# One-head attentions without spread queries, a smoothing sum on two engines, and key masks one step earlier

### What is the reference?

```python
h = concat([tok_ref(x, W, b),          # 64 tokens from each image: Haar wavelet maps, resized to 8x8
            txt_ref(x_txt, emb)], 1)   # 128 tokens: rows of emb smoothed with 5 taps (0.1, 0.2, 0.4, 0.2, 0.1)
h = h + attn0(layernorm(h))            # one head of 64: softmax(q k^T) v
h = h + ffn0(layernorm(h))
h = h + attn1(layernorm(h)); h = h + ffn1(layernorm(h))
h = h + attn2(layernorm(h))            # one head of 64, as attn0
h = h + ffn2(layernorm(h))
h = h + attn3(layernorm(h))            # four heads of 16
h = h + ffn3(layernorm(h))
```

### What does the change do?

Three parts. First, the smoothing: the first 3072 of the 6272 columns are summed on TensorE, as five matmuls per bank with a scaled identity, and copied out by ScalarE; VectorE sums the rest. The table is loaded and stored in two pieces, the second weight pack is loaded after the table is stored and not before, the loops are unrolled, and the gathers take their indices from the tokens' own tile into a buffer for all eight groups. Second, the one-head attentions score straight from the normed tokens: for each sample two matmuls over 64 rows (128 and 64 queries); the spread copies are gone, and the order of rows in the turned probabilities follows. Third, in the heads attention the last two key masks are both made in step 4.

```diff
@@ embedding
+        wide, banks = (ROWS + TAPS - 1) * D, 6
+        near = banks * 512
...
-            sp.dma_start(rows_of[:, :], table).then_inc(table_loaded, 16)
+            sp.dma_start(rows_of[:, 0:near + (TAPS - 1) * D], table[:, 0:near + (TAPS - 1) * D]).then_inc(near_loaded, 16)
             load(sp, 0, 0)
+            sp.wait_ge(near_kept, banks)
+            sp.dma_start(smooth.rearrange("(p r) d -> p (r d)", p=P)[:, 0:near], smoothed[:, 0:near]).then_inc(near_stored, 16)
             sp.wait_ge(summed, TAPS)
-            sp.dma_start(smooth.rearrange("(p r) d -> p (r d)", p=P), smoothed[:, :]).then_inc(table_stored, 16)
+            sp.dma_start(smooth.rearrange("(p r) d -> p (r d)", p=P)[:, near:ROWS * D],
+                         smoothed[:, near:ROWS * D]).then_inc(table_stored, 16)
+            sp.dma_start(weights_b, pack_b).then_inc(loaded_b, 16)
...
-                    nc.gpsimd.tensor_copy(index[:, u, :], chip.tokens[:, bass.ds(k * group, group)]).then_inc(indexed, 1)
-                    pool.wait_ge(indexed, k + 1)
...
+            for k in range(lanes_all):
+                for j in range(group):
+                    nc.gpsimd.indirect_dma_start(
+                        text[:, k, j, :], None, smooth,
+                        bass.IndirectOffsetOnAxis(ap=chip.tokens[:, k * group + j:k * group + j + 1], axis=0),
+                    ).then_inc(fetched[k], 16)
...
+            for n in range(banks):
+                for tap, weight in enumerate(TAP_WEIGHTS):
+                    at = tap * D + n * 512
+                    last = nc.tensor.matmul(chip.psum[:, n, :], scaled[:, weights.index(weight), :], rows_of[:, at:at + 512],
+                                            start=(tap == 0), stop=(tap == TAPS - 1))
+                last.then_inc(near_done, 1)
+            pe.wait_ge(near_kept, banks)
             loop(pe, body)
...
+            act.dma_start(rows_of[:, near + (TAPS - 1) * D:wide], table[:, near + (TAPS - 1) * D:wide]).then_inc(far_loaded, 16)
...
+                if first(it):
+                    for n in range(banks):
+                        act.wait_ge(near_done, n + 1)
+                        nc.scalar.activation(smoothed[:, n * 512:(n + 1) * 512], chip.psum[:, n, :],
+                                             ACT.Copy).then_inc(near_kept, 1)
...
-                row = rows_of[:, tap * D:(tap + ROWS) * D]
+                row = rows_of[:, tap * D + near:(tap + ROWS) * D]
@@ attention (both one-head stages)
             def score(u, q):
-                pe.wait_ge(xb_ready, q + 1)
                 pe.wait_ge(ym_ready, q + 1)
...
-                for c in range(3):
+                for first, count in ((0, P), (P, T - P)):
                     for pair in range(2):
-                        last = nc.tensor.matmul(scores_of(u)[:, c, pair, :],
-                                                xb[:, u, 3 * pair + c, :, :].rearrange("p b t -> p (b t)"),
-                                                ym[:, u, pair * T:(pair + 1) * T], start=True, stop=True)
+                        at = pair * T
+                        for b in range(2):
+                            half = slice(64 * b, 64 * b + 64)
+                            out = scores_of(u)[:, b, pair, :] if first == 0 else scores_of(u)[half, 2, pair, :]
+                            last = nc.tensor.matmul(out, xn[half, u, at + first:at + first + count],
+                                                    ym[half, u, at:at + T], start=True, stop=True)
...
-                        last = nc.tensor.transpose(chip.psum[:, 3 * u + s, c * P:(c + 1) * P], probs, ident)
+                        turned = chip.psum[:, 3 * u + s, 0:QN].rearrange("p (b t) -> p b t", b=2)
+                        out = turned[:, c, 0:P] if c < 2 else turned[:, :, P:T]
+                        last = nc.tensor.transpose(out, probs, ident)
...
-            def spread_queries(u, q):
-                pool.wait_ge(xn_ready, q + 1)
...
-                for b in range(2):
-                    half = slice(64 * b, 64 * b + 64)
-                    last = nc.gpsimd.tensor_copy(xb[half, u, :, b, :],
-                                                 xn[half, u, :].rearrange("p (c t) -> p c t", t=64))
-                last.then_inc(xb_ready, 1)
@@ heads_attention
-                    for h in {3: (0, 1), 4: (2,), 5: (3,)}.get(s, ()):
+                    for h in {3: (0, 1), 4: (2, 3)}.get(s, ()):
@@ build
-                    sp.dma_start(weights_b[:, :], pack_b).then_inc(loaded_b, 16)
```

More of the change, by code:

```diff
@@ L108, in loop, with embedding @@
                 body(it)
-def embedding(chip, images, table, smooth):
+def embedding(chip, images, table, smooth, weights_b, pack_b, loaded_b):
     nc, op, ident = chip.nc, chip.operand, chip.operand["ident_a"]
@@ L134, in embedding @@
         maps = sb("maps", [P, 2, 2, 2, 4, side])
[L135 to L139, removed]
+        wide, banks = (ROWS + TAPS - 1) * D, 6
+        near = banks * 512
+        table_sbuf = sb("table", [P, wide + ROWS * D])
+        rows_of, smoothed = table_sbuf[:, 0:wide], table_sbuf[:, wide:wide + ROWS * D]
+        lanes_all = chip.quads // 4
+        text = table_sbuf[:, 0:lanes_all * group * D].rearrange("p (k j d) -> p k j d", k=lanes_all, j=group)
+        weights = sorted(set(TAP_WEIGHTS))
+        scaled = sb("scaled", [P, len(weights), P])
+        scaled_ready, near_done, near_kept, near_stored, pool_passed = (
+            sem("scaled_ready"), sem("near_done"), sem("near_kept"), sem("near_stored"), sem("pool_passed"))
         loaded = [sem(f"loaded_{s}") for s in range(4)]
-        fetched = [sem(f"fetched_{u}") for u in range(2)]
+        fetched = [sem(f"fetched_{k}") for k in range(lanes_all)]
         rows_done, by_row_act, by_row_dve = sem("rows_done"), sem("by_row_act"), sem("by_row_dve")
@@ L146, in embedding @@
         summed, text_turned = sem("summed"), sem("text_turned")
-        table_loaded, table_stored = sem("table_loaded"), sem("table_stored")
+        near_loaded, far_loaded, table_stored = sem("near_loaded"), sem("far_loaded"), sem("table_stored")
         text_act, text_dve = sem("text_act"), sem("text_dve")
@@ L155, in loop @@
         def loop(eng, body):
[L156 to L159, removed]
+            for it in range(chip.quads // 8):
+                body(it)
         def pairs_of(k):
@@ L175, in _ @@
         def _(sp):
-            sp.dma_start(rows_of[:, :], table).then_inc(table_loaded, 16)
+            sp.dma_start(rows_of[:, 0:near + (TAPS - 1) * D], table[:, 0:near + (TAPS - 1) * D]).then_inc(near_loaded, 16)
             load(sp, 0, 0)
+            sp.wait_ge(near_kept, banks)
+            sp.dma_start(smooth.rearrange("(p r) d -> p (r d)", p=P)[:, 0:near], smoothed[:, 0:near]).then_inc(near_stored, 16)
             sp.wait_ge(summed, TAPS)
-            sp.dma_start(smooth.rearrange("(p r) d -> p (r d)", p=P), smoothed[:, :]).then_inc(table_stored, 16)
-            with sp.Fori(1, chip.quads // 8) as it:
+            sp.dma_start(smooth.rearrange("(p r) d -> p (r d)", p=P)[:, near:ROWS * D],
+                         smoothed[:, near:ROWS * D]).then_inc(table_stored, 16)
+            sp.dma_start(weights_b, pack_b).then_inc(loaded_b, 16)
+            for it in range(1, chip.quads // 8):
                 load(sp, it, 0)
@@ L184, in _ @@
         def _(pool):
[L185 to L190, removed]
-                    nc.gpsimd.tensor_copy(index[:, u, :], chip.tokens[:, bass.ds(k * group, group)]).then_inc(indexed, 1)
-                    pool.wait_ge(indexed, k + 1)
[L193 to L198, removed]
+            pool.wait_ge(near_stored, 16)
             pool.wait_ge(table_stored, 16)
             pool.sem_inc(pool_passed, 1)
-            loop(pool, body)
+            for k in range(lanes_all):
[4 more added lines that the diff above has]
+                    ).then_inc(fetched[k], 16)
         @block.tensor
@@ L252, in body @@
                 for u, k in lanes:
-                    pe.wait_ge(fetched[u], 16 * group * (it + 1))
+                    pe.wait_ge(fetched[k], 16 * group)
                     for g in range(8):
                         last = nc.tensor.transpose(chip.bank(u, g // 4)[:, g % 4 * TT:(g % 4 + 1) * TT],
-                                                   text[:, u, 2 * g:2 * g + 2, :].rearrange("p b d -> p (b d)"), ident)
+                                                   text[:, k, 2 * g:2 * g + 2, :].rearrange("p b d -> p (b d)"), ident)
                     last.then_inc(text_turned, 1)
+            pe.wait_ge(scaled_ready, len(weights))
+            pe.wait_ge(near_loaded, 16)
+            for n in range(banks):
[5 more added lines that the diff above has]
+            pe.wait_ge(near_kept, banks)
             loop(pe, body)
@@ L302, in body @@
                                           chip.bank(u, 1).rearrange("p (g t) -> p g t", t=TT)).then_inc(text_dve, 1)
-            dve.wait_ge(table_loaded, 16)
```

(51 more changed lines are left out.)

### What did one profiled run look like?

One profiled execution on the slowest core, in us unless ns is written; L12 is line 12 of the kernel. 1 busy time (PEld: TensorE's weight loads), 2 busy tenths in 40 slices (PEclk: granted clock), 3 DMA queues, 4 the chain that ended last, 5 costly groups with the idle time before them and its releaser, 6 DMA issues. The chain is left out here.

```text
span 3894.6 us, 63379 instructions
## 1 busy us (share of the span) xinstructions
PE 3460.1 (89%) x20332; PEld 1778.1 (46%) x20332; DVE 2113.7 (54%) x5231; ACT 2232.0 (57%) x6319; POOL 620.4 (16%) x948
## 2 busy tenths in 40 slices
PE   2469989999999998997999989999788889988998
PEld 1237734444444444664447743333344444444444
DVE  3137745555555553553447755555477777774444
ACT  0037745555555554665547756666577777774444
POOL 2731100000000000001331100000344444430000
PEclk7679999999999999998999989999899999999999
DMA  6620000000000000110000000000000000000000
GB/s 205 158 91 0 0 1 1 0 0 0 0 0 0 0 0 3 27 23 14 0 0 0 0 1 1 0 0 0 1 1 0 0 0 0 0 1 11 17 17 20
DMA packets 64834, 57.65 MB, mean 15 GB/s; under 512 B 47476, under 2 KB 62068, under 8 KB 64244
## 3 DMA queue, kind: packets, MB, share of 16 engines
q1 hardware_dynamic: 53366, 39.65, 4.2%
q10 hardware_dynamic: 7296, 12.85, 1.3%
q0 software_dynamic: 4096, 4.20, 0.5%
HBM read 40.88 MB, written 9.50 MB: 13 GB/s over the span
## 5 line engine op out<-in xcount | busy, mean ns | idle before, releaser
L1027 ACT ACTIVATE f_hid<-psum 128x384 f32<-128x384 f32 x1024 | 427.7, 493 | 304.5 <-PE psum L930 303.3
L1109 DVE TENSOR_TENSOR f_xg<-psum,f_xa 128x384 f32<-128x384 f32 x512 | 285.1, 557 | 451.5 <-PE psum L918 448.5
L930 PE MATMUL psum<-f_xg,f_folded 64*128 64x384 f32 x2048 | 400.5, 510 | 0.0
L944 PE MATMUL psum<-f_hid,weights_b_sbuf 128*64 128x384 f32 x2048 | 373.4, 485 | 0.0
L2383 ACT ACTIVATE a_prob<-psum,a_peak 128x192 f32<-128x192 f32 x768 | 312.8, 431 | 18.7 <-DVE a_peak L2471 18.6
L930 PEld LDWEIGHTS psum<-f_xg,f_folded 64*128 64x128 f32 x2048 | 177.1, 186 | 183.1 <-issue 122.8
L2471 DVE TENSOR_REDUCE a_peak<-psum 128x4 f32<-128x768 f32 x192 | 183.7, 957 | 132.3 <-PE psum L2240 78.4
L2521 POOL TENSOR_SCALAR a_even<-a_prob,a_inverse 128x192 f32<-128x192 f32 x192 | 151.0, 786 | 438.3 <-DVE a_inverse L2452 438.3
L2363 ACT ACTIVATE a_prob_t<-psum 128x384 f32<-128x384 f32 x192 | 95.4, 497 | 182.0 <-PE psum L2254 182.0
L2254 PE MATMUL psum<-weights_b_sbuf,a_even 128*128 128x128 f32 x1152 | 165.4, 280 | 35.8 <-ACT a_even L2370 24.2
L364 DVE TENSOR_TENSOR f_xn<-psum,f_norm_rstd 128x384 f32<-128x384 f32 x128 | 71.1, 556 | 231.6 <-ACT f_norm_rstd L359 231.6
(11 more groups left out here) (291 smaller groups left out, 7134.9 us busy)
## 6 DMA issues: line engine op xcount, KB each, us to landing
emb_image<-images ACTq DMA_DIRECT2D x8, 1568.0 KB, 15.7
emb_image<-images SPq DMA_DIRECT2D x8, 1568.0 KB, 17.6
a_z<-a_o SPq DMA_DIRECT2D x256, 24.0 KB
weights_c_sbuf<-pack_c SPq DMA_DIRECT2D x1, 4510.5 KB, 13.6
out<-f_tokens SPq DMA_DIRECT2D x64, 64.0 KB, 1.7
emb_rows_of<-table SPq DMA_DIRECT2D x1, 3264.0 KB, 20.4
smooth<-emb_smoothed SPq DMA_DIRECT2D x1, 3136.0 KB, 10.1
weights_b_sbuf<-pack_b SPq DMA_DIRECT2D x1, 2498.5 KB, 11.6
```

The source lines that it names most:

```text
L930: nc.tensor.matmul(chip.psum[:, 2 * (e % 2) + b, 0:QN], folded[half, e * F0:(e + 1) * F0], xg[half, e % ring, :], start=True, stop=True).t ...
L944: last = nc.tensor.matmul(chip.psum[64 * b:64 * b + 64, 4, 0:QN], op["f0_w2"][:, e * D:(e + 1) * D], hid[:, e % ring, b, :], start=False, ...
L1027: last = nc.scalar.activation(hid[:, e % ring, b, :], chip.psum[:, 2 * (e % 2) + b, 0:QN], ACT.Relu)
L1109: nc.vector.tensor_tensor(xg[:, e % ring, :], chip.psum[:, 5, 0:QN], xa[:, u, :], ALU.mult).then_inc(xg_ready[e], 1)
```

### How fast was the old version?

| what | before |
| --- | --- |
| time, median of 3 runs | 3893.18 us (3892.93 to 3894.79) |
| time of the profiled execution | 3896.31 us |
| span of the profiled execution | 3894.6 us |
| TensorE busy | 3460.1 us (89%) |
| ScalarE busy | 2232.0 us (57%) |
| VectorE busy | 2113.7 us (54%) |
| GpSimd busy | 620.4 us (16%) |
| TensorE's granted clock, mean | 0.958 of full speed |

### Did it help?

Change in run time: -1.3%.

The changed kernel takes 3841.24 us (median of 4 runs, 3839.4 to 3845.36), the kernel before 3893.98 us beside it: a ratio of 0.9866, with a 95% interval of 0.9849 to 0.9883, or 52.7 us less. The prediction was 3836 us, with a range of 3814 to 3856. The profiled execution took 3840.42 us; its span is 3838.7 us, 55.9 us shorter than that of before.

A forecast was written before the change was run, and what follows sets the result against it. The kernel was taken as a row of stages, each paced by its own loop. Embedding 15, one-head attentions 2 and heads attention 40 sum to 57 us less, so 3836 us, range 3814 to 3856.

The forecast's parts named there:

- The step of the prediction: Heads attention: with the last mask 1.7 us sooner, ScalarE's 1.29 us wait for transposes goes, 31 times, 40 us.
- The room foreseen for GpSimd's scaling: Heads attention: the GpSimd scaling behind the masks comes 0.3 us later and has room.
- The reason as given: One-head attentions: ScalarE is the loop of the 7.47 us per quad; the score is in neither its work nor its 1.60 us wait.
- The embedding's 15 us: Embedding, paced by text gathers: an earlier start of the gathers and index-copy gaps that go, put together at 15 us.
- a start of the gathers 9 us sooner: Embedding: with the smoothing sum split over two engines and both parts stored by 58 us, gathers start some 9 us sooner.
- seven gaps of 0.7 us around index copies: Embedding: seven gaps of about 0.7 us between gathers, around the index copies, go.
- The near part: Embedding: the near part of the table, estimated loaded at 17 us and summed at 48.
- The 28: Embedding: TensorE's 60 passes of 512 columns take about 28 us at full clock, up to 56 at half.
- The prediction's way to a slower kernel: One-head row halves don't overlap (+42 us), smoothing at half clock throughout (+9), against the masks' 40: 3904 us; slower 0.03.

### Why was the prediction right?

The main cause of the 52.7 us is the key mask. In the heads attention TensorE waited 1.48 us in every quad for the last of GpSimd's four key masks, and ScalarE, which had run out of work for 1.29 us, waited for what came behind it. The step of the prediction was that this second wait, not the first, is what the stage loses, and that 31 quads make it 40 us. With the masks alone moved the kernel was 43.7 us faster (3852.94 against 3896.66), the stage went from 774.8 to 731.7 us, and ScalarE's waits for the transposes in it went down by just those 43.1 us (182.0 to 138.9). In the full change the stage gave 41.3, and its steady quads took 21.88 us where they took 23.18: 1.30 us each, the second wait's 1.29 and not the first's 1.48. The room foreseen for GpSimd's scaling, which now stands behind two masks, was there: its product was ready 0.8 us before the matmul that reads it.

The one-head attentions were forecast to give about nothing (0 to 0.05 us per quad, 2 us in all), although TensorE was busy for 94% of them and its score would shrink. That held: with the new scores alone a quad took 7.474 us against 7.472, and the kernel 3.7 us less (none to 7). The score did shrink, from 2.11 to 1.72 us (1.6 foreseen), and most of the 0.4 us became a wait of TensorE, 0.32 us, for the normed tokens. The 2.4 us by which the two stages shrank in the full change came at the ends of one of them and not in its quads, and are within what stages differ by between programs. The reason as given was only half shown. That the score is off the chain is shown by the run. That the chain goes through the product, its copy and the exponentials is argued from the timeline: a run meant to lengthen that copy by 0.3 us lengthened it by 0.07 and decides nothing, and the way over VectorE's copy of the centred tokens is as long within 0.1 us.

The embedding's 15 us were mis-sized: 11.9 came. The sum had two terms, a start of the gathers 9 us sooner and seven gaps of 0.7 us around index copies that go (14 us, which the prediction writes as 15), and both were right. The near part was loaded at 16.35 us (17 foreseen), TensorE's 60 passes took 28.55 us (28), all was summed at 45.5 (48), and the gathers began at 57.1 (58), 9.9 us sooner. The 28 was met in part by luck: at the pace of the later banks, 4.29 us each, all six would have taken 25.7, and the first alone took 2.8 us more. The index copies gone gave 4.8 us; a run with eight of them put back shows the seven gaps at the same price. Two terms were missing. One is a pause of 2.21 us in the last group of gathers, before, which became 0.30 as between the others; its cause is not known. So the last text tokens were in place 16.8 us sooner. The other is the stage's end: the barrier also waits for GpSimd's queue to drain, which ended 2.1 us after the last gather's issue before and hid behind the last tokens, and now ends 9.2 us after it and 5.0 us after the tokens. The rows used for the prediction don't hold that drain; the trace of before does, but there no work was waiting on it. The two missing terms, 1.9 us more and 5.0 us less, cancel in part. The drain's cause is open: breaks put back between all groups, or before the last one, left it at 9.2 us, in the first case with all indices read from a separate tile, as in the kernel before. Among what still differs from the kernel before are the unrolled loop and the one buffer for all groups, which takes away a wait for a free buffer.

The prediction's way to a slower kernel, row halves that don't overlap and a smoothing at half pace throughout, didn't come: the row halves do overlap (1.72 us for 16 passes that one after another would take 2.8), and TensorE's sum slowed only in its first bank (7.1 us from its start to ScalarE's copy, and 4.29 us for each of the five that followed).

### What carries over to other kernels?

A busy engine isn't the one that sets a loop: follow the chain round once, engine by engine, and price only what lies on it; here 0.4 us off TensorE, busy for 94% of the stage, gave nothing, and a key mask ready 1.9 us sooner on GpSimd, busy for 16% of the kernel, gave 41 us. When a producer's wait ends in a consumer's wait, take the consumer's number, if the consumer is in the loop (1.29 us and not 1.48; 1.30 came off each quad). And when a stage's last work moves forward, look at everything that its closing barrier waits for, queues that drain included: they are nobody's wait until the others have gone.

### What did the runs show of the hardware that was not expected?

GpSimd's queue takes 9.2 us from the issue of the last of 128 gathers to the end of its drain when the gathers stand unrolled in the program, in five kernels alike (last issue and drain's end at 217.0 and 226.2 us in the changed kernel, 221.2 and 230.4 with eight breaks, 217.3 and 226.5 with one, 216.5 and 225.7 with the copy of ym in halves and with the new embedding alone). It takes 2.1 to 2.2 us in the three that ran them in a loop, 32 in each turn. In the changed kernel the data of the last gathers was turned from 218.5 us on, and no DMA packet moved from 221 to 226 us, so the drain waits for something other than data; what it is, no run shows.

Two matmuls on different row halves that write into one PSUM bank, each to its own 64 partitions, overlap as those do that write into two banks: in the changed score the busy time of the eight passes into the banks 0 and 1 and of the eight into the bank 2 was

```profile
333.25:334.16 0.91, 0.85 (x8) 0.63 (x8) 1.00 0.00 0
334.16:335.05 0.89, 0.87 (x10) 0.47 (x8) 1.00 0.00 0
```

(stretch and its length in us; TensorE busy, weight loads busy, granted clock, DMA share, GB/s; the second stretch also holds two passes' records that began in the first). The Trainium skill, page "TensorEngine Tiling (Array Packing)", section "Restrictions and Gotchas", says that different row tiles cannot access the same PSUM bank at the same time. Here, with the outputs on different partitions, the passes into one bank took 0.87 us where eight one after another would take 1.4 (at 0.176 each), so this trace shows no such limit for them.
